# Half of the row transform moved into the mode multiplication, with a new channel order of pixel rows

## The diff under test

`om` is laid out as (half of ky, channel, part, ky in the half), so that one 128 wide matmul operand holds four channels of 16 ky instead of two channels of 32 ky. The row transform of ky 0 to 15 (`early_over_kx`) is issued after the multiplication of ky 20 to 27, in 8 groups of 4 matmuls, each copied out by ACT in 8 pieces (`take_early`) into `th`, which is now allocated for the whole program. The last stage transforms only ky 16 to 31: 4 groups of 8 matmuls, all ahead of the convolution loop, each copied in 8 pieces of 32 partitions. Channels of pixel rows stand in the order `PIXEL_ORDER`, in which the 16 channels of one operand quarter are neighbours; the host permutes `x_b`, the kernels and the output, and the second norm's statistics are put in that order by a small matmul (`reorder_stat`). There are 15 weight slots instead of 16, and `a_gh` lies in `late`. The constants for the row transform are loaded while weights stream. The split of the taps into float16 parts goes from POOL to ACT and DVE, and `wt` from SBUF to PSUM.

```diff
-SLOTS = 16
+SLOTS = 15
+ROOM_SLOTS = 8
...
+    f = f.reshape(2, 2, NKY // 2, W).transpose(1, 0, 2, 3).reshape(2 * NKY, W)
...
+    ch = np.tile(PIXEL_ORDER, 2)
+    put("pair_all", (k % C) // GRP == ch[m] // GRP)
+    put("to_pixels", k == ch[m])
...
+QUARTERS = 4
+PIXEL_ORDER = np.array([QUARTERS * (t % (C // QUARTERS)) + t // (C // QUARTERS) for t in range(C)])
...
-        om = sb("om", [P, C // 2, 2, 2, NKY])
+        om = sb("om", [P, 2, C, 2, NKY // 2])
+        th = sb("th", [P, H // ROWS, ROWS // 2, C])
...
-        gw = late[:, 4 * chunk:4 * chunk + C * P].rearrange("p (c k) -> p c k", c=C)
-
-        gh_halves = (om[:, :, :, :, :].rearrange("p o a f y -> p (o a f y)").rearrange("p (c k) -> p c k", k=P), sb("a_gh", [P, C // 2, P]))
+        gw = th[:, :, :, :].rearrange("p h r c -> p (h r c)").rearrange("p (c k) -> p c k", c=C)
+
+        gh_halves = (om[:, :, :, :, :].rearrange("p h o f y -> p (h o f y)").rearrange("p (c k) -> p c k", k=P),
+                     late[:, 4 * chunk:6 * chunk].rearrange("p (c k) -> p c k", k=P))
...
-            for n in range(NX, SLOTS):
-                if n == NX + 4:
-                    sync.wait_ge(turned, NTR + GIVEN)
+            for n in (8, 9, 10, 11, 14, 12, 13):
+                if n == 12:
+                    sync.wait_ge(hdft_done, NHG + GIVEN)
...
+                if n == NBK * (EARLY_FROM - 4):
+                    sync.dma_start(cst[:, LATE_CONST:EH_END], cst_in[:, LATE_CONST:EH_END]).then_inc(eh_in, 16)
+            sync.dma_start(cst[:, EH_END:], cst_in[:, EH_END:]).then_inc(late_consts_in, 16)
...
+                if q == NOT - 1:
+                    pe.wait_ge(early_taken, EARLY)
...
                             last = nc.tensor.matmul(ps[at:at + half, S0 + q % 2, i * P:(i + 1) * P],
-                                                    om[:, :, a, 0, 8 * q + 2 * i + e], ident, start=True, stop=True)
+                                                    own(8 * q + 2 * i + e)[:, half * a:half * a + half], ident, start=True, stop=True)
...
+            def early_over_kx(j):
+
+                m, g = j // (EARLY // 2), j % (EARLY // 2)
+                if j == 0:
+                    pe.wait_ge(eh_in, 16)
+                    pe.wait_ge(cross_evac, 4)
+                    pe.wait_ge(squares_done, 2)
+                else:
+                    pe.wait_ge(early_taken, j)
+                for i in range(EG):
+                    last = nc.tensor.matmul(ps[:, EARLY_BANK, i * P:(i + 1) * P], om[:, 0, QUARTERS * (EG * g + i):QUARTERS * (EG * g + i + 1), :, :].rearrange("p a f y -> p (a f y)"),
+                                            con("eh")[:, m * P:(m + 1) * P], start=True, stop=True)
+                last.then_inc(early_done, 1)
+
             for n in range(NKY):
                 multiply(n)
+                if 0 <= n - EARLY_FROM < EARLY:
+                    early_over_kx(n - EARLY_FROM)
...
+            def take_early(j):
+
+                m, g = j // (EARLY // 2), j % (EARLY // 2)
+                act.wait_ge(early_done, j + 1)
+                for a in range(QUARTERS):
+                    src = ps[32 * a:32 * a + 32, EARLY_BANK, :].rearrange("p (i m e r) -> p e m r i", i=EG, e=2, r=ROWS // 2)
+                    for e in range(2):
+                        at = C // QUARTERS * a + EG * g
+                        last = nc.scalar.activation(th[64 * e:64 * e + 32, 16 * m:16 * m + 16, :, at:at + EG], src[:, e, :, :, :], ACT.Copy)
+                last.then_inc(early_taken, 1)
+
             act.wait_ge(var_ready, 1)
             nc.scalar.activation(rstd[:, 4, :], rstd[:, 3, :], ACT.Sqrt).then_inc(sqrt_done, 1)
             for n in range(NKY):
+                if 0 <= n - EARLY_FROM < EARLY:
+                    take_early(n - EARLY_FROM)
...
-                nc.vector.tensor_reduce(om[:, :, :, 0, n], picked[:, n % 2, :, :, :].rearrange("p k i (a o) -> p o a (k i)", a=2),
+                nc.vector.tensor_reduce(own(n), picked[:, n % 2, :, :, :].rearrange("p k i o -> p o (k i)"),
...
-    T_BANKS = (4, 6, 2, 6, 4, 6, 2, 2)
-    T_ACT = (2, 4, 5, 6, 7)
-    T_AT = {2: 6, 5: 7}
-    NORM_IN = 2
+    T_BANKS = (4, 6, 2, 6)
+    T_DVE = (2, 4, 0, 2)
+    PIECES = [(a, e) for a in range(QUARTERS) for e in range(2)]
+    W_BANK = 4
     PAUSE = 2
...
-    n_dve = lambda d: sum(i not in T_ACT for i in range(d + 1))
...
-        y_bank_of = lambda h: 2 if h in (1, 3) else 0
+        y_bank_of = lambda h: 2 if h == 2 else 0
...
-            src = ps[64 * a:64 * a + 64, T_BANKS[d]:T_BANKS[d] + 2, :]
+            src = ps[32 * a:32 * a + 32, T_BANKS[d]:T_BANKS[d] + 2, :]
             src = src.rearrange("p b (i m e r) -> p e m r (b i)", i=CT // 2, m=NH // 2, e=2)[:, e, :, :, :]
-            c = C // 2 * a + CT * (d % NTH)
+            c = C // QUARTERS * a + CT * (d % NTH)
             m = NH // 2 * (d // NTH)
-            return th[64 * e:64 * e + 64, m:m + NH // 2, :, c:c + CT], src
+            return th[64 * e + 32:64 * e + 64, m:m + NH // 2, :, c:c + CT], src
...
+            def reorder_stat():
+
+                nc.tensor.matmul(ps[:, 1, 2:4], con("to_pixels"), stat[:, 1:3], start=True, stop=True)
+                nc.tensor.matmul(ps[:, 1, 4:5], con("to_pixels"), dev0[:, 0:1], start=True, stop=True).then_inc(stat_in_pixel_order, 1)
...
-                    if d < NTH and i % PAUSE == 0:
+                    if d == 0 and i == CT // 2:
+                        reorder_stat()
+                    if d == 1 and i == 2:
+                        group_sums()
+                    if i % PAUSE == 0:
 
                         nc.tensor.matmul(ps[:, T_BANKS[d] + i // 4, i % 4 * HH:i % 4 * HH + 1], halves[:, :], halves[:, 0:1],
                                          start=True, stop=True)
-                    if d == NORM_IN and i == CT // 2:
-                        norm_sum()
                     last = nc.tensor.matmul(ps[:, T_BANKS[d] + i // 4, i % 4 * HH:(i % 4 + 1) * HH],
-                                            om[:, CT * (d % NTH) + i, :, :, :].rearrange("p a f y -> p (a f y)"),
+                                            om[:, 1, QUARTERS * (CT * (d % NTH) + i):QUARTERS * (CT * (d % NTH) + i + 1), :, :].rearrange("p a f y -> p (a f y)"),
                                             eh[:, d // NTH * HH:(d // NTH + 1) * HH], start=True, stop=True)
                 last.then_inc(t_done, 1)
 
...
                     d = NTH * (h // (NH // 2) + 1) - 1
...
-                if h >= 2:
-
-                    pe.wait_ge(y_added, h - 1 if h < LEAD else h)
+                if h == 2:
+                    pe.wait_ge(t_act, T_BANKS.index(2) + 1)
+                elif h >= 1:
+
+                    pe.wait_ge(y_added, h - 1 if h == 3 else h)
...
             over_kx(0)
             over_kx(1)
-            group_sums()
+            norm_sum()
             over_kx(2)
+            over_ky(0)
             over_kx(3)
-            over_kx(4)
-            over_ky(0)
-            over_kx(5)
             over_ky(1)
             over_ky(2)
-            keep_running(8)
             over_ky(3)
-            keep_running(10)
+            keep_running(12)
             for k in range(NBLK):
                 for i in ORDER[:2]:
                     product(k, i)
                 if k + LEAD < NH:
                     over_ky(k + LEAD)
-                if k in T_AT:
-                    over_kx(T_AT[k])
                 for i in ORDER[2:]:
                     product(k, i)
 
...
...
-            def take_t(d):
-
+            def take_t(d, lo=None, hi=None):
+                lo, hi = (T_DVE[d], len(PIECES)) if lo is None else (lo, hi)
                 act.wait_ge(t_done, d + 1)
-                for a in (0, 1) if d in T_ACT else (0,):
-                    for e in range(2):
-                        to, src = t_views(d, a, e)
-                        last = nc.scalar.activation(to, src, ACT.Copy)
+                for a, e in PIECES[lo:hi]:
+                    to, src = t_views(d, a, e)
+                    last = nc.scalar.activation(to, src, ACT.Copy)
+                if hi < len(PIECES):
+                    return
                 last.then_inc(t_act, 1)
+
+            def high_taps():
+                act.wait_ge(centred, 1)
+                nc.scalar.activation(flat(wh), flat(wt), ACT.Copy).then_inc(wh_made, 1)
 
             def high(h):
 
...
...
             take_t(0)
-            take_t(1)
             root_sd()
+            take_t(1, 4, 6)
             root_fro()
+            take_t(1, 6, 8)
             take_t(2)
-            take_t(3)
-            take_t(4)
+            high_taps()
             high_first(0)
             high_first(1)
-            take_t(5)
+            take_t(3)
+            high(1)
             for k in range(NBLK):
                 plus_minus(k)
-                if k == 0:
-                    high(1)
                 if k + 2 < NH:
                     high(k + 2)
-                if k in T_AT:
-                    take_t(T_AT[k])
...
```

(112 more changed lines are left out.)

9 lines of the change are left out of this document (4 added, 5 removed).

## The program it belongs to

```python
# layer 0: group norm (32 groups of 2 channels), spectral convolution, residual
u_ft = rfft2(gn(x), axes=(1, 2))
top = einsum('bxyi,ioxy->bxyo', u_ft[:, :32, :32, :], w_pos)      # complex, 64 x 64 per mode
bot = einsum('bxyi,ioxy->bxyo', u_ft[:, h - 32:, :32, :], w_neg)
out_ft = zeros; out_ft[:, :32, :32] = top; out_ft[:, h - 32:, :32] = bot
x = x + irfft2(out_ft, s=(h, w), axes=(1, 2))
# layer 1: group norm, 3 x 3 convolution of 64 to 64 channels, residual
x = x + conv3x3(gn(x), kernels)
```

## Where the time went without the edit

| | us |
|---|---|
| time, median of 2 runs | 504.01 (503.42 to 504.61) |
| the profiled execution: its own time | 506.55 |
| the profiled execution: span of the slowest core | 504.8 |
| spans of the 8 cores | 499.5 to 504.8 |
| granted TensorE clock, mean, per core | 0.888 to 0.922 |
| busy: PE | 397.8 (79%) |
| busy: DVE | 405.4 (80%) |
| busy: ACT | 177.4 (35%) |
| busy: POOL | 228.4 (45%) |

### Profiler output for the unedited kernel

The page is one execution under the profiler, slowest core; times in us unless marked ns, Lnnn a source line. Parts: engine busy times, 40 slices in busy tenths (PEclk is TensorE's granted clock), DMA queues, the critical chain, the costliest instruction groups (busy, mean ns, idle before and its releaser), DMA issues. The chain is left out here.

```text
span 504.8 us, 5977 instructions; the slowest of 8 cores (499.5 to 504.8 us)
## 1 busy us (share of the span) xinstructions
PE 397.8 (79%) x2270; PEld 175.0 (35%) x2270; DVE 405.4 (80%) x500; ACT 177.4 (35%) x195; POOL 228.4 (45%) x110
## 2 busy tenths in 40 slices
PE   1765698465745674566779979999999999999996
PEld 1211174110200120102127835554444454545442
DVE  3576684699999587558766569999999999999995
ACT  0575631200100020002004555865555555555561
POOL 0055500000000000000000599999999999999970
PEclk9999999679888578658999999999999999999999
DMA  7999999999999999999973442555555455552232
GB/s 216 316 329 327 336 333 334 329 319 327 326 341 334 327 339 322 339 332 330 338 251 100 153 167 64 156 167 168 164 166 171 158 168 166 168 166 85 83 116 104
DMA packets 23196, 119.04 MB, mean 236 GB/s; under 512 B 2112, under 2 KB 2368, under 8 KB 10880
## 3 DMA queue, kind: packets, MB, share of 16 engines
q1 hardware_dynamic: 23168, 118.66, 72.5%
HBM read 101.74 MB, written 16.91 MB: 235 GB/s over the span
## 5 line engine op out<-in xcount | busy, mean ns | idle before, releaser
L1283 POOL TENSOR_TENSOR b_vb<-b_yb 128x1024 f32<-128x1024 f32 x31 | 109.9, 3547 | 0.0
L1289 POOL CAST b_wh<-b_wt 128x1024 f16<-128x1024 f32 x1 | 1.0, 1037 | 217.6 <-DVE b_wt L1184 217.6
L1212 DVE SCALAR_TENSOR_TENSOR b_zl<-b_vb,b_sc,b_zh 128x2048 f16<-128x2048 f32 x31 | 83.4, 2692 | 3.1 <-ACT b_zh L1083 3.1
L1005 PE MATMUL ps<-b_zh,b_wh 128*128 128x512 f16 (+2 forms) x288 | 77.1, 356 | 3.9 <-DVE b_zl L1212 1.7
L1005 PE MATMUL ps<-b_zl,b_wh 128*128 128x512 f16 (+2 forms) x288 | 76.8, 355 | 0.0
L1005 PE MATMUL ps<-b_zh,b_wl 128*128 128x512 f16 (+2 forms) x288 | 76.7, 355 | 0.0
L1099 ACT ACTIVATE b_pm<-ps,stat,b_sc 128x512 f32<-128x512 f32 (+1 forms) x66 | 47.1, 763 | 78.9 <-DVE b_ob L1233 66.5
L595 PE MATMUL ps<-room,cst 128*32 128x512 f32 x256 | 46.4, 836 | 33.9 <-DVE cst L715 18.7
L723 DVE TENSOR_TENSOR m_picked<-ps,cst 128x512 f32<-128x512 f32 x62 | 42.1, 699 | 31.9 <-PE ps L595 31.0
L1083 ACT ACTIVATE b_zh<-b_vb,b_sc 128x2048 f16<-128x2048 f32 x31 | 61.9, 1998 | 14.4 <-POOL b_vb L1285 14.4
L595 PE MATMUL ps<-late,cst 128*32 128x512 f32 x256 | 40.0, 716 | 32.5 <-DMA late<-w_all 15.1
(11 more groups left out here) (156 smaller groups left out, 411.5 us busy)
## 6 DMA issues: line engine op xcount, KB each, us to landing
room<-w_all SPq DMA_DIRECT2D x32, 1024.0 KB, 13.1
late<-w_all SPq DMA_DIRECT2D x32, 1024.0 KB, 12.9
room<-x SPq DMA_DIRECT2D x16, 1024.0 KB, 20.3
b_xt<-x_b SPq DMA_DIRECT2D x16, 1024.0 KB, 7.1
out<-b_ob SPq DMA_DIRECT2D x32, 512.0 KB, 3.1
cst<-constants SPq DMA_DIRECT2D x1, 552.5 KB, 3.8
cst<-constants SPq DMA_DIRECT2D x1, 357.5 KB, 11.8
kw<-kernels SPq DMA_DIRECT2D x1, 144.0 KB, 5.6
```

The lines of the kernel that those rows point to most:

```text
L1005: last = nc.tensor.matmul(ps[:, CV + i, at * PH:(at + len(pairs)) * PH], w[:, part, 2 * side:2 * side + 2, :].rearrange("p q o -> p (q o)" ...
L1212: v.scalar_tensor_tensor(z_slot(zl, h), v_slot(h), col["rstd"], z_slot(zh, h), ALU.mult, ALU.subtract).then_inc(z_lo, 1)
L1283: nc.gpsimd.tensor_tensor(vb[:, h % VB, :, 0:2, :], cols[:, :, :, 0:PH], cols[:, :, :, 1:1 + PH], ALU.subtract)
```

## Timing with the edit

New time over old: 0.9951, so close to no change.

The changed kernel took 501.95 us (median), the kernel before 504.66 us in the same comparison. The ratio is 0.9951, 95% interval 0.9936 to 0.9965: about 2.5 us less (1.8 to 3.2 us), where 6.4 us less was forecast. In some executions of either kernel the cores of one die run slow; ratios and means here leave those out.

A forecast was written before the change was run, and what follows sets the result against it. Prediction: DMA bounds the multiplication, copies feeding the first row over ky the last stage's start, PE the convolution loop. 504.0 + 0.4 (constants) - 3.4 (start) - 3.4 (loop) = 497.6 us, range 494.5 to 501.5 us.

The forecast's parts named there:

- The early groups in the multiplication: Multiplication: 8 groups of 4 matmuls and 64 ACT copies fit into idle time, costing nothing; constants among the weights cost 0.4 us.
- At the start of the last stage: Start of last stage: first row over ky about 3.5 us sooner, chain to first convolution matmul keeps its length: -3.4 us.
- In the convolution loop: Convolution loop: removing two row transform groups from busy PE gives at most -4.0 us, counted as -3.4 us for DVE catching up.
- The strongest way to the other side: Multiplication ends several us later, PE's clock falls for a few us of convolution: about 507 us; no separate chance given.

## Review

### Why the prediction was wrong

**The main cause.** The change was to gain 6.8 us in the last stage (3.4 at its start, 3.4 in the convolution loop), less 0.4 us for constants; the kernel became 2.5 us faster and its last stage 2.6 us shorter. The loop gave almost nothing: its pace is 6.37 us a block before and after, though the matmuls of two row transform groups left it. For each group of rows POOL makes three passes that split its columns, and DVE forms the low float16 part (here the low part: a scalar_tensor_tensor with both tensor operands in SBUF). These passes and the low part exclude each other. After the change 1.13 + 1.86 + 1.23 us of passes and 2.15 us of low part follow each other without a gap; before it, 1.75 + 1.24 + 1.24 and 2.15 us. With the two groups of matmuls (3.96 us) taken out of the old kernel's loop alone, the last stage went from 230.8 to 230.3 us. With 0.86 us a block less PE work in the changed kernel the pace stayed 6.374 us, and with half of DVE's first join of a block (the addition of its first sums from PSUM, 0.5 us) gone besides, 6.373 us. So neither PE's work nor DVE's other work sets the pace. No run shortened the low part or put one of its operands elsewhere: that it and the passes set the pace is read from these fixed distances and from what the other runs ruled out.

The Trainium skill (SBUF — State Buffer, Who interferes with whom) says that a DVE instruction with two SBUF inputs contends with a GpSimd instruction that reads SBUF, and that whichever is issued first holds the ports for its whole instruction while the other is blocked. The traces agree: POOL's 1.28 us pass lasts 3.33 us when it is issued in the low part, and the low part lasts 2.94 us behind a pass and 2.35 us in the last group of rows, when POOL has finished. The same section says that a DVE instruction with at most one SBUF input, outside DVE's 2-port modes, doesn't contend. The joins agree: 1.27 us beside a pass of POOL, 1.28 us after POOL's last.

**Step by step.**

- The early groups in the multiplication were to cost nothing but 0.4 us of DMA for their constants. This held in size: DMA's share stayed 1.00 while ACT did 21 us more work, and the mean span of the cores fell by 2.1 us (standard error 0.2) where the last stage fell by 2.6, which leaves about 0.5 us. The same difference for five variants of the changed kernel is 0.2 to 0.6 us, and 0.1 us for the old kernel with only the loop's two groups of matmuls left out. Whether the constants or the added matmuls and copies cost it, no run shows.
- At the start of the last stage, the first row over ky was to come 3.5 us sooner and the chain behind it up to the first convolution matmul to keep its length: -3.4 us. The first half nearly held: 3.0 us sooner. The second half did not: the first convolution matmul came only 1.8 us sooner in the stage (22.69 us instead of 24.45). What counts is POOL's first pass, and that came 3.0 us sooner (DVE's first join 3.3 us). About 1 us of it was lost again to a new wait of POOL (ledger below), so the start was worth 2.0 us instead of 3.4.
- In the convolution loop PE was busy 180 of 180 us and both groups of the row transform lay on the chain, so removing them was to give 4.0 us, or 3.4 because DVE would lose the pauses in which it catches up. This is the step that failed: it gave 0.6 us, all of it behind POOL's last pass. Full busy time and the chain named PE, but POOL, which this step left out, was busy 178.5 of the same 180 us and DVE 174. PE started the loop ahead of DVE, which did not wait for it in the first five blocks. The two groups used up that lead. Only then did DVE wait for PE, 0.38 us in block 5 and 0.04 us in block 27. (From this an estimate of PE's own work: it regains 0.34 us in 22 blocks, so it needs about 6.36 us a block, just under the 6.37 us of POOL and DVE.) While DVE waited, its low part was shorter by about the same time, 2.46 us instead of the 2.94 us that it took with the two groups' matmuls left out. So the waits for PE cost nothing: they were a part of the time for which DVE's low part would otherwise have been held up by a pass.

**The ledger along POOL**, in us of the last stage, counted from DVE's first instruction in it, on the slowest core of each profile:

| | before | after | difference |
|---|---|---|---|
| start to POOL's first pass | 15.69 | 12.69 | -3.00 |
| POOL's first pass to the end of its last | 202.29 | 203.29 | +1.00 |
| from there to the end | 12.83 | 12.24 | -0.59 |
| sum | 230.81 | 228.22 | -2.59 |

The second line holds a new wait that the change brought: the third group's pixels are now added behind DVE's last copy of the row transform, and POOL stands idle for 0.91 us. With that one addition moved ahead of the copy the stage took 227.3 us. The third line is the only thing that less PE work in the loop bought: with the two groups' matmuls alone taken from the old kernel it was 12.2 us too, and with 0.86 us a block less PE work in the changed kernel 11.3 us. Of the 4.2 us by which the last stage fell short of the forecast 6.8, the loop accounts for 2.8 us (0.6 instead of 3.4) and the start for 1.4 us (2.0 instead of 3.4).

The strongest way to the other side named a late multiplication and a fall of PE's clock. The multiplication was late by about half a microsecond, not by several. The clock did fall, on some cores, and cost less than 0.1 us (below).

### What to carry to other kernels

An engine that is 100% busy on the chain that ended last is not yet the bound of a loop: compare the period with the sum of what excludes each other on all engines, and ask how far the busy engine is ahead. Where POOL runs passes next to DVE instructions with two SBUF operands, add up their times as if one engine did them. That sum is rough: what the four take alone, 1.89 + 1.28 + 1.28 + 2.35 = 6.80 us, is 0.4 us above the period here. It says nothing of how much a cut will give, as with one pass of 1.24 us left out the period did not fall. Look for passes of one shape with two durations, and for a DVE instruction that always ends the same time after a pass. Here the gain came from starting POOL's first pass earlier (3.0 us) and, with one addition moved, from leaving POOL no gap (0.9 us), not from relieving PE.

### What the runs showed of the hardware

- Time for which an instruction is held up counts as busy. Between 310 and 480 us POOL was busy 170.00 of 170 us before and after, though one pass of each group of rows lasted 3.33 us instead of 1.28, or 3.94 instead of 1.89.
- Less work can lengthen the period: with one POOL pass of 1.24 us left out it rose from 6.375 to 6.446 us. In the timeline POOL's long pass then waits for DVE's addition and starts just ahead of the low part, which it delays.
- Two paces lay within 0.02 us of each other, PE's own (estimated at 6.36 us) and that of POOL's passes with the low part (6.37 us), so that the old profile could be read either way; runs that cut PE's work told them apart.
- The granted clock of TensorE was 0.53 between 293.46 and 297.00 us on core 2 of the changed kernel, which is near the lower of its two levels, 1.2 GHz of 2.4; PE had stood idle for 2.08 us just before. The pause alone does not decide it: core 1 had the same one (2.07 us) and kept full speed. Its stage took 228.18 us, only 0.04 us less than core 2's 228.22 us: at full speed PE waited 0.66 us for pixels and 0.73 us for the second block's low part, waits that the slower matmuls of core 2 filled.
